# Relative-position logits stored head by head instead of interleaved by four, one band read per query tile, and a reordered path from the second job to the attention heads

## The chip, the cores and the metric

One Trainium2 chip, all 8 cores, one launch. Each core computes one half (256 tokens) of one of four sequences; the cores exchange nothing. The metric is the device time in microseconds of the slowest core. Five engines of a core matter here: TensorE (PE; its weight loads are PEld), VectorE (DVE), ScalarE (ACT), GpSimd (POOL) and SyncE (SP), which issues nearly all DMAs. They run their own instruction streams in order and meet only at semaphores.

## The reference, cut to what matters

```python
# x: [4, 512, 128]; ffn = 8 experts (hidden 352, top 2) plus a shared expert (hidden 192), SwiGLU
x = x + 0.5 * ffn(layernorm(x))
x = x + attn(layernorm(x))
x = x + 0.5 * ffn(layernorm(x))

# attn: 16 heads of 8 dimensions, with learned relative-position logits
logits = einsum('bhqd,bhkd->bhqk', q, k) * scale
logits = einsum('lbhd,hmd->lbhm', q4, used)        # [query, b, head, 2L-1], from rel_emb [16, 199, 8]
logits = logits.at[:, :, :pad_len].add(-NEG)       # beyond 99 positions: -1e8
logits = logits.at[:, :, -pad_len:].add(-NEG)
x = x.reshape(bh, L + 1, 2 * L - 1)                # the skew: row q is shifted by q
probs = softmax(logits + pos); out = probs @ v
```

Two things follow. A query sees only keys up to 99 positions away, so for a tile of 128 queries only 228 keys (first tile) or 328 keys (second tile) can matter. And each query has 199 relative logits per head which have to be shifted by the query's own number to line up with its keys. [...]

The batch index of the queries that feed the relative logits is scrambled by the reference's reshape: the queries of the relative logits belong to other tokens than those of the core's own half. The kernel calls these tokens "afar".

## The kernel before

**Jobs.** Each core runs three feed-forward jobs: job 0 over 356 columns (256 "afar" tokens and 100 tokens of halo), job 1 over its own 256 tokens, and, after attention, job 2 over the same 256 tokens. A job has 24 units of up to 128 hidden rows; each unit is one round: six matmuls "up" (L983 to L987: high and low parts of the weights by high and low parts of x), ACT's Silu (L825, `th`), DVE's product (L697, `g`), POOL's product with the gate weight (L549, `gc`), and, five rounds later, the matmul "down" (L1020). Units that are made of two experts' remainders need a `join` by ACT (L853) before POOL can weigh them. In each group of four experts the last unit is such a joined one.

**One list of steps.** `all_steps()` writes the order of all work by hand. Every engine walks the same list `STEPS` and issues its own part of each step; so the list sets each engine's queue, and a step that waits holds everything behind it on that engine. `warm` steps are transposes of the identity into a bank nobody reads: they only keep PE busy.

**Relative logits.** During job 1 PE computes 16 `piece`s (L1071; two heads each, 400 columns, for query tile 0 and then tile 1). ACT copies each from PSUM to the tile `rl` (L901). `rl` is laid out `[j, position, r]` with the four heads r of a group j interleaved, so that the copy writes, and everything later reads, one element every 16 bytes:

```python
return (rl[:, j, QL:QL + NREL, row:row + 2].rearrange("p w r -> p r w"), ...)   # piece_move, before
```

SP then writes `rl` to the DRAM scratch `rel_rows` with 8 DMAs of 460 KB (L500; rows of 3680 bytes, one per partition), each row shifted by one position against the one above. After the last of them it reads the skewed band back with 16 DMAs, 8 for each query tile, each for 16 partitions (L511; rows of up to 3440 bytes). Positions outside what is read are -1e8 because POOL has cleared the whole band tile beforehand: `clear`, once 2880 columns in round 0 and eight times 752 columns in rounds 20 to 32. The tile `band` holds the first-layer weights until then. Two POOL memsets (`pad`) set the margins in `rl`.

**From job 1 to the heads.** `drain 1` (ACT copies the sum out), `back 1` (PE turns it), `add 1` (DVE, L703), layer norm number 3 over both tiles together (`stat` L606, `variance` L612 and L614, `rsqrt` on POOL L536, `scale` L623), `turned 1` (PE L1036, ACT L866), `proj` q and k (PE L1045, ACT L887, DVE L714), `pick` (PE L1054/L1055 spreads the heads; ACT L893 copies q, DVE L720 copies k, in two halves of 8 heads), `v` (PE L1062, DVE L726), then the heads. PSUM banks 5 to 7 go round among these steps; each waits till the bank's last reader has left.

**Heads.** `head_steps()` runs 8 groups of 4 heads (4 groups per query tile) in a pipeline of three stages: in pass g, `dot` (PE L1092, 4 products q k) and `score` (DVE L740: PSUM logits plus band, with the row's maximum; `low` L748 on DVE for even heads and L570 on POOL for odd ones turns it into maximum minus logits); the transposes and exponentials of group g-1 (`turn`, PE L1105; `exp`, ACT L908); the products with v of group g-2 (`pv`, PE L1127). `dot` n waits for `score` n-4. Between them stand the asides of the finished tile 0: `oback`, `onorm` (pass 6), `oturn` (6), `oproj` (6), `oadd`, `stat`, `variance` (DVE, behind the scores of group 7), `rsqrt`, `scale`, and `flip` (PE, pass 8), which prepare tile 0's third layer norm. After the last exponential, ACT loads the Silu table (`function 2`, L831), and then copies the outputs (`keep`, L916) on which PE's `oback` (L1136) waits. The tail does the same for tile 1, padded with `warm` steps.

## Time and profile before

| what | value |
|---|---|
| time, median of 3 runs | 191.99 us (191.76 to 192.21) |
| profiled execution's own time | 192.32 us |
| its span, slowest core (core 1) | 190.5 us |
| spans of the 8 cores | 185.7 to 190.5 us |
| mean granted TensorE clock, core 1 | 0.924 |
| PE busy | 165.6 us (87%) |
| DVE busy | 96.5 us (51%) |
| ACT busy | 94.6 us (50%) |
| POOL busy | 85.8 us (45%) |

The span runs from the first to the last instruction of a core; the 1.8 us between it and the time lie around it. All moments below are microseconds from the span's start, on core 1 unless another core is named. In that execution the first 14 us wait for weights, jobs 0 and 1 fill 14 to 99, the path to the heads 99 to 109, the heads 109 to 150, the tail 150 to 156, and job 2 the rest. A busy PE is not a PE at its peak: the granted clock can be 1.0 (2.4 GHz) or 0.5 (1.2 GHz), and a window's mean lies between.

### The profile page before, as it was taken

How to read it: one execution, taken by the hardware profiler on the slowest of the kernel's cores; microseconds unless marked ns; L12 is line 12 of the kernel's file. 1: busy time of each engine (PE TensorE's matmuls, PEld its weight loads, DVE VectorE, ACT ScalarE, POOL GpSimd, SP SyncE). 2: the span in 40 equal slices, each digit the busy share in tenths (PEclk: the TensorE clock that was granted, in tenths of full speed). 3: DMA queues.
4: the chain of work that ended last, by engine and by line, in shares of the span. 5: the costliest groups of instructions: out<-in, count | busy, mean ns of one | idle time of the engine just before them, and what ended most of it. 6: DMA issues, size and time to landing. Idle time of an engine off the chain costs nothing.

```text
span 190.5 us, 3337 instructions; the slowest of 8 cores (185.7 to 190.5 us)
## 1 busy us (share of the span) xinstructions
PE 165.6 (87%) x1090; PEld 136.7 (72%) x1090; DVE 96.5 (51%) x279; ACT 94.6 (50%) x221; POOL 85.8 (45%) x117
## 2 busy tenths in 40 slices
PE   0395999999999999999996869999649789999992
PEld 0293988888888799877985735556426579999981
DVE  1428544746998384122315596797481139223331
ACT  3246257577844355999722424345235315464430
POOL 3283387747899765434413022132130010766560
PEclk9999589999999999999999995557996999999998
DMA  5999940000000000065699999000000000000000
GB/s 103 249 298 327 325 156 3 0 3 0 0 5 0 0 0 3 16 281 230 265 143 133 130 131 129 5 0 3 0 0 3 0 2 0 5 0 0 3 2 28
DMA packets 7009, 14.20 MB, mean 75 GB/s; under 512 B 976, under 2 KB 3856, under 8 KB 6864
## 3 DMA queue, kind: packets, MB, share of 16 engines
q1 hardware_dynamic: 6704, 13.88, 30.0%
q8 instruction: 9, 0.15, 0.4%
q10 hardware_dynamic: 288, 0.11, 0.2%
q14 instruction: 8, 0.07, 0.2%
HBM read 10.09 MB, written 3.90 MB: 73 GB/s over the span
## 4 chain that ended last, share of the span: by engine, by line
PE 68%; DVE 8%; issue 8%; ACT 5%; DMA 4%; SPq 3%; POOL 2%; DVEq 0%; ACTq 0%; POOLq 0%
PE bank L1020 16%; PE bank L983 10%; PE bank L987 9%; PE bank L984 9%; PE bank L1105 7%; DMA band<-w_in 4%; PE bank L1002 4%; PE bank L1127 3%; PE bank L1092 2%; ACT rl L901 2%; DVE weight L740 1%; PE bank L1071 1%; PE bank L1054 1%; DVE sc L740 1%; PE bank L948 1%
## 5 line engine op out<-in xcount | busy, mean ns | idle before, releaser
L549 POOL TENSOR_TENSOR g<-g,weight 128x256 f32<-128x256 f32 (+1 forms) x66 | 53.7, 832 | 42.8 <-DVE g L697 17.6
L983 PE MATMUL bank<-xhi,w_hi 128*128 128x256 f32 (+1 forms) x144 | 56.4, 392 | 3.3 <-DVE g L697 2.3
L697 DVE TENSOR_TENSOR g<-th,bank 128x256 f32<-128x256 f32 (+1 forms) x66 | 29.5, 452 | 45.2 <-ACT th L825 42.7
L825 ACT ACTIVATE th<-bank 128x256 f32<-128x256 f32 (+1 forms) x72 | 29.8, 418 | 39.4 <-PE bank L987 37.8
L1020 PE MATMUL bank<-g,w 128*128 128x256 f32 (+1 forms) x144 | 47.5, 415 | 0.1
L987 PE MATMUL bank<-xlo,w_hi 128*128 128x256 f32 (+1 forms) x144 | 44.2, 307 | 0.0
L984 PE MATMUL bank<-xhi,w_lo 128*128 128x256 f32 (+1 forms) x144 | 44.1, 306 | 0.0
L983 PEld LDWEIGHTS bank<-xhi,w_hi 128*128 128x128 f32 x144 | 28.3, 197 | 8.3 <-DVE g L697 2.8
L984 PEld LDWEIGHTS bank<-xhi,w_lo 128*128 128x128 f32 x144 | 28.3, 197 | 3.3 <-issue 0.4
L987 PEld LDWEIGHTS bank<-xlo,w_hi 128*128 128x128 f32 x144 | 28.0, 194 | 0.1
L1020 PEld LDWEIGHTS bank<-g,w 128*128 128x128 f32 x144 | 22.7, 191 | 1.6 <-POOL g L549 0.8
L908 ACT ACTIVATE g<-bank 128x256 f32<-128x256 f32 (+1 forms) x32 | 13.4, 437 | 18.0 <-PE bank L1105 17.1
L536 POOL TENSOR_TENSOR rstd<-ve,mhalf 128x3 f32<-128x3 f32 (+2 forms) x6 | 4.2, 708 | 22.4 <-DVE ve L614 22.4
L740 DVE CUSTOM_DVE_ANT_0 weight<-bank,band 128x328 f32<-128x328 f32 x16 | 11.3, 747 | 5.5 <-PE bank L1092 5.5
L901 ACT COPY rl<-bank 128x398 f32<-128x398 f32 x16 | 12.8, 915 | 0.1
L570 POOL TENSOR_SCALAR weight<-weight,smax 128x328 f32<-128x328 f32 x8 | 4.9, 613 | 14.7 <-DVE smax L740 14.7
L960 PE MATMUL bank<-ident,xn 128*128 128x128 f32 x7 | 1.9, 351 | 10.7 <-DVE xn L623 10.6
L1127 PE MATMUL bank<-g,v 128*32 128x128 f32 (+1 forms) x160 | 11.0, 359 | 0.0
L1002 PE MATMUL bank<-ident,spread 128*128 128x128 f32 x56 | 10.7, 288 | 0.0
L948 PE MATMUL bank<-ident 128*128 128x128 f32 x77 | 10.6, 274 | 0.0
L570 POOL TENSOR_SCALAR sc<-sc,smax 128x228 f32<-128x228 f32 x8 | 3.8, 475 | 14.9 <-DVE smax L740 14.9
L799 ACT CAST w_hi<-band 128x384 fp32r<-128x384 f32 (+3 forms) x16 | 7.7, 507 | 4.7 <-DMA band<-w_in 4.6
(104 smaller groups left out, 226.3 us busy)
## 6 DMA issues: line engine op xcount, KB each, us to landing
rel_rows<-rl SPq DMA_DIRECT2D x8, 460.0 KB, 2.9
band<-rel_rows SPq DMA_DIRECT2D x9, 215.0 KB, 13.5
band<-w_in SPq DMA_DIRECT2D x10, 192.0 KB, 6.9
sc<-pick_in SPq DMA_DIRECT2D x1, 1024.0 KB, 11.7
w<-w_in SPq DMA_DIRECT2D x2, 384.0 KB, 8.2
band<-w_in SPq DMA_DIRECT2D x2, 256.0 KB, 7.7
w<-w_in SPq DMA_DIRECT2D x1, 512.0 KB, 9.7
band<-w_in SPq DMA_DIRECT2D x2, 224.0 KB, 8.8
```

Of the source, the lines that this page charges most:

```text
L549: nc.gpsimd.tensor_tensor(gc[0:m, at, 0:w], g[0:m, n % G_RING, 0:w], weight[0:m, UNITS[u][0][0], 0:w], ALU.mult).then_inc(s_gc, 1)
L697: nc.vector.tensor_tensor(to, th[0:m, n % TH_RING, 0:w], h3, ALU.mult).then_inc(s_g, 1)
L740: nc.vector.tensor_tensor_reduce(scored(n), bank[:, DOT_BANK + n % ROWS_OF_HEADS, 0:count], skew[qt][:, h // 4, :, h % 4], 1.0, -3e38, ALU ...
L825: nc.scalar.activation(th[0:m, n % TH_RING, 0:w], bank[0:m, b1, c1:c1 + w], ACT.Silu).then_inc(s_th, 1)
L901: nc.scalar.copy(*piece_move(m)).then_inc(s_rl, 1)
L908: nc.scalar.activation(pT[:, n % PT_RING, 0:w], bank[:, TURN_BANK + n % 2, 0:w], ACT.Exp, scale=-1.0).then_inc(s_pT, 1)
L983: mm(out, hi_w[:, cols], hi_x, start=True, stop=False)
L984: mm(out, lo_w[:, cols], hi_x, start=False, stop=False)
L987: ins = mm(out, hi_w[:, cols], lo_x, start=False, stop=True)
L1002: ins = nc.tensor.transpose(bank[:, b, i * P:(i + 1) * P], comb[:, i, e:e + 1].broadcast_to([P, P]), ident[:])
L1020: mm(bank[:, Y_BANK, 0:w], w2[0:m, u, :], hidden, start=(u == 0), stop=(u == NU - 1)).then_inc(s_y, 1)
L1127: ins = mm(bank[VW * row:VW * (row + 1), O_BANK[part], j * P:(j + 1) * P], v[0:m, kt, n % H, :], pT[0:m, n % PT_RING, kt * P:(kt + 1) * P] ...
```

## The change

- **Layout.** `rl` becomes `[head, position]`, contiguous in position. Each of the 8 write DMAs carries four heads as separate rows of 796 bytes (4 for each partition). The band tile becomes `[head, key]`, so `score` reads 228 or 328 adjacent elements where it read every fourth.
- **Band read.** The scratch rows get margins of 128 positions on either side of each head. SP fills them with -1e8 by four DMAs of 1 MB (rows of 512 bytes) from a constant that POOL sets at the start, right behind the weight loads in SP's order. The band is read with one DMA per query tile over all 128 partitions: 2048 rows of 912 bytes (1.87 MB), then 2048 rows of 1312 bytes (2.69 MB). The 16 reads (3.08 MB), all `clear` steps, and `pad` are gone.
- **Copies.** Odd pieces are copied by DVE, even ones by ACT, each with its own semaphore.
- **Units.** In the second group of four experts the last joined unit is moved one place ahead, so that a job's last weighed unit is a plain one.
- **Path to the heads.** 1 `warm` transpose instead of 3 in each of the five last rounds of job 1; layer norms for the two own tiles one after the other (numbers 3 and 4; the later ones become 5 and 6); `proj` and `pick` with k ahead of q; 8, 12, 4 and 9 `warm` transposes along the way; `v` of the own tiles moved behind the first group's `dot` and `score`, with 8 `warm`s; POOL's addition `xb` and the fill of tile 1's score margins moved behind groups 2 and 1.
- **Table load.** `function 2` is moved from behind the last exponential to behind `oturned` of the tail.

```diff
-NORMS = [JOBS[0], JOBS[1], JOBS[0], JOBS[1]] + [(t,) for t in JOBS[2]]
+NORMS = [JOBS[0], JOBS[1], JOBS[0]] + [(t,) for t in JOBS[1]] + [(t,) for t in JOBS[2]]
...
-            UNITS += [[(e0 + i - 1, 2 * P, REST), (e0 + 3, 2 * P + (i - 1) * THIRD, THIRD)]]
+            UNITS.insert(len(UNITS) - (e0 + i == E - 1), [(e0 + i - 1, 2 * P, REST), (e0 + 3, 2 * P + (i - 1) * THIRD, THIRD)])
...
-GROUP = 16
-QL = GROUP
-QP = QL + NREL + QL - 1
+PAD = P
+QP = PAD + NREL + PAD
 ROW = H * QP
-QS = P * (ROW + 4)
-QW = NREL + GROUP
+QS = P * (ROW + 1)
...
+            steps += {0: [("v", 1), ("warm", 8, COOL_BANK)], 1: [("fill", 1)], 2: [("xb",)]}.get(g, [])
...
-                steps += [("function", 2)] if n + 2 == QT * H else []
...
-    tail = [("oback", *KEEPS[2]), ("onorm", *KEEPS[2]), ("oturn", last), ("oturned", last), ("oproj", last), ("oadd", last),
+    tail = [("oback", *KEEPS[2]), ("onorm", *KEEPS[2]), ("oturn", last), ("oturned", last), ("function", 2), ("oproj", last), ("oadd", last),
...
-    spread_out([("clear", i + 1) for i in range(CLEAR_PARTS)], rounds, 20, 20 + 13)
...
-        rounds[i].append(("warm", 3, DOT_BANK, 2 * NU - 3))
+        rounds[i].append(("warm", 1, DOT_BANK, 2 * NU - 3))
...
-    steps += [("drain", 1), ("function", 1), ("warm", 3, DOT_BANK), ("back", 1), ("warm", 6, DOT_BANK)] + [("add", 1, t) for t in JOBS[1]]
-    steps += [("stat", 3, t) for t in JOBS[1]] + [("variance", 3), ("warm", 6, DOT_BANK)] + [("rsqrt", 3), ("warm", 6, DOT_BANK)]
-    steps += [("scale", 3), ("warm", 2, DOT_BANK), ("turned", 1), ("warm", 4, DOT_BANK)]
-    steps += [("proj", "q"), ("proj", "k"), ("warm", 2, DOT_BANK)]
-    steps += [("pick", what, half) for half in range(2) for what in ("q", "k")] + [("v", 1), ("warm", 3, DOT_BANK)]
+    steps += [("drain", 1), ("function", 1), ("warm", 3, DOT_BANK), ("back", 1), ("warm", 8, DOT_BANK)]
+    for n, t in ((3, 0), (4, 1)):
+        steps += [("add", 1, t), ("stat", n, t), ("variance", n), ("rsqrt", n)]
+    steps += [("warm", 12, DOT_BANK), ("scale", 3), ("scale", 4), ("turned", 1), ("warm", 4, DOT_BANK), ("proj", "k"), ("proj", "q"), ("warm", 9, DOT_BANK)]
+    steps += [("pick", what, half) for half in range(2) for what in ("k", "q")]
...
-        skew = [... .rearrange("p (j w r) -> p j w r", j=NJ, r=4) ...]
+        skew = [... .rearrange("p (h w) -> p h w", h=H) ...]
...
-            return (rl[:, j, QL:QL + NREL, row:row + 2].rearrange("p w r -> p r w"),
+            return (rl[:, 4 * j + row:4 * j + row + 2, :],
...
+            sp.wait_ge(s_neg, 1)
+            for qt in range(QT):
+                for c0 in (0, PAD + NREL):
+                    dst = bass.AP(scratch.tensor, scratch.offset + qt * QS + c0, [[ROW + 1, P], [QP, H], [1, PAD]])
+                    sp.dma_start(dst, band[:, 2 * WUP:2 * WUP + H * PAD].rearrange("p (h w) -> p h w", h=H)).then_inc(s_pad, 16)
             for qt in range(QT):
                 for j in range(NJ):
-                    sp.wait_ge(s_rl, qt * PAIRS + 2 * j + 2)
-                    dst = bass.AP(scratch.tensor, scratch.offset + qt * QS + j * 4 * QP, [[ROW + 4, P], [1, 4 * QP]])
+                    for copied in s_rl:
+                        sp.wait_ge(copied, qt * NJ + j + 1)
+                    dst = bass.AP(scratch.tensor, scratch.offset + qt * QS + 4 * j * QP + PAD, [[ROW + 1, P], [QP, 4], [1, NREL]])
+                    sp.dma_start(dst, rl[:, 4 * j:4 * j + 4, :]).then_inc(s_rw[qt][j], 16)
...
-                for a in range(P // GROUP):
-                    c0 = max(GROUP * a, WIN_AT[qt])
-                    width = GROUP * a + QW - c0
-                    src = bass.AP(scratch.tensor, scratch.offset + qt * QS + GROUP * a * (ROW + 4) + 4 * (QL - 1 + c0 - GROUP * a),
-                                  [[ROW, GROUP], [4 * QP, NJ], [1, 4 * width]])
-                    dst = skew[qt][GROUP * a:GROUP * (a + 1), :, c0 - WIN_AT[qt]:c0 - WIN_AT[qt] + width, :]
-                    sp.dma_start(dst.rearrange("p j w r -> p j (w r)"), src).then_inc(s_sk[qt], 16)
+                src = bass.AP(scratch.tensor, scratch.offset + qt * QS + PAD - 1 + WIN_AT[qt], [[ROW, P], [QP, H], [1, KEYS[qt][1]]])
+                sp.dma_start(skew[qt], src).then_inc(s_sk[qt], 16)
...
+            nc.gpsimd.memset(band[:, 2 * WUP:2 * WUP + H * PAD], NEG).then_inc(s_neg, 1)
             nc.gpsimd.memset(v[:], 1.0).then_inc(s_ones, 1)
...
+            def piece(m):
+                if m % 2:
+                    if m >= PAIRS:
+                        dve.wait_ge(s_rw[m // PAIRS - 1][m % PAIRS // 2], 16)
+                    dve.wait_ge(s_r, m + 1)
+                    nc.vector.tensor_scalar(*piece_move(m), 1.0, None, ALU.mult).then_inc(s_rl[1], 1)
...
-                                               skew[qt][:, h // 4, :, h % 4], 1.0, -3e38, ALU.add, ALU.max,
+                                               skew[qt][:, h, :], 1.0, -3e38, ALU.add, ALU.max,
```

## Rows read from the trace of the kernel before

**Rows 1.** The page: the chain that ended last, by engine.
```profile
PE 68%; DVE 8%; issue 8%; ACT 5%; DMA 4%; SPq 3%; POOL 2%; DVEq 0%; ACTq 0%; POOLq 0%
```

**Rows 2.** The cores: span and mean granted clock of the fastest.
```profile
core 3: 185.7 us, clock 0.966
```

**Rows 3.** Windows of core 1: stretch, length, busy us of PE, PEld, DVE, ACT, POOL, clock, DMA share, GB/s.
```profile
16.00:24.00 8.00, 5.67 (x23) 5.24 (x22) 5.33 (x17) 2.59 (x6) 1.76 (x2) 0.64 1.01 323
...
110.00:113.50 3.50, 2.10 (x9) 1.22 (x10) 3.50 (x15) 0.51 (x2) 0.97 (x3) 1.00 1.04 131
114.00:130.00 16.00, 16.00 (x110) 9.52 (x108) 12.47 (x45) 6.54 (x17) 4.27 (x9) 0.50 0.33 43
...
131.00:149.00 18.00, 12.05 (x136) 8.53 (x132) 8.69 (x28) 8.41 (x19) 3.01 (x5) 0.91 0.00 1
```

**Rows 4.** The same of core 3.
```profile
115.00:138.00 23.00, 18.04 (x197) 11.30 (x196) 19.52 (x67) 10.03 (x26) 7.38 (x13) 1.00 0.12 16
```

**Rows 5.** PE on core 1, the up matmuls that start rounds: with pieces, then without (job 2).
```profile
77.97 0.28 PE L983 MATMUL bank<-xhi,w_hi 128*128 128x256 f32 x1
...
92.15 0.34 PE L983 MATMUL bank<-xhi,w_hi 128*128 128x256 f32 x1
...
180.28 0.47 PE L983 MATMUL bank<-xhi,w_hi 128*128 128x256 f32 x1
...
181.42 0.47 PE L983 MATMUL bank<-xhi,w_hi 128*128 128x256 f32 x1
```

**Rows 6.** Instruction groups by shape, core 1: count, busy us, mean ns of one.
```profile
L901 ACT COPY rl<-bank 128x398 f32<-128x398 f32 x16 | 12.8, 915 | 0.1
...
L893 ACT CAST q_afar<-bank 128x512 fp32r<-128x512 f32 x2 | 1.1, 589 | 0.5 <-PE bank L1055 0.5
...
L740 DVE CUSTOM_DVE_ANT_0 weight<-bank,band 128x328 f32<-128x328 f32 x16 | 11.3, 747 | 5.5 <-PE bank L1092 5.5
...
L740 DVE CUSTOM_DVE_ANT_0 sc<-bank,band 128x228 f32<-128x228 f32 x16 | 8.3, 559 | 2.0 <-PE bank L1092 1.9
...
L697 DVE TENSOR_TENSOR g<-th,bank 128x256 f32<-128x256 f32 x44 | 18.2, 419 | 32.6 <-ACT th L825 32.5
L697 DVE TENSOR_TENSOR g<-th,bank 128x356 f32<-128x356 f32 x22 | 11.3, 519 | 12.5 <-ACT th L825 10.2 <-POOL g L549 2.3
```

**Rows 7.** Core 1 in order of time, from job 1's end to the heads.
```profile
99.79 2.35 PE L948 MATMUL bank<-ident 128*128 128x128 f32 x20
...
102.24 1.13 DVE L623 TENSOR_SCALAR xn<-x,mv,rstd 128x128 f32<-128x128 f32 x2 [0.88 <-POOL rstd L536]
...
109.38 0.38 PE L1092 MATMUL bank<-k,q 32*128 32x228 f32 x4
...
112.51 0.66 PE L1105 MATMUL bank<-ident,sc 128*128 128x128 f32 x4
```

**Rows 8.** PE on core 1 in the heads and behind them.
```profile
118.41 0.56 PE L1092 MATMUL bank<-k,q 32*128 32x228 f32 x4
...
122.17 0.65 PE L1092 MATMUL bank<-k,q 32*128 32x328 f32 x4
...
149.05 0.55 PE L1136 MATMUL bank<-ident,oT 128*128 128x128 f32 x3 [0.84 <-ACT oT L916]
```

**Rows 9.** PE on core 3 in the heads, at the full clock.
```profile
117.17 0.66 PE L1105 MATMUL bank<-ident,sc 128*128 128x128 f32 x4
...
118.15 0.71 PE L1105 MATMUL bank<-ident,sc 128*128 128x128 f32 x4
...
132.49 0.87 PE L1105 MATMUL bank<-ident,weight 128*128 128x128 f32 x6
...
133.85 0.87 PE L1105 MATMUL bank<-ident,weight 128*128 128x128 f32 x6
...
138.26 0.30 PE L960 MATMUL bank<-ident,xn 128*128 128x128 f32 x1 [2.97 <-DVE xn L623]
```

**Rows 10.** SP's queue on core 1: start, length, the 16 band reads.
```profile
93.79 10.04 SPq L511 DMA_DIRECT2D band<-rel_rows  x16
```

More of the change, by code:

```diff
@@ L99 @@
 GROUPS = QT * H // ROWS_OF_HEADS
-FILLS = sum((k0 > 0) + (k0 + count < KEY_TILES[qt] * P) for qt, (k0, count) in enumerate(KEYS))
-CLEAR_PARTS = 8
-CLEAR_AT = [(2 * WUP, BAND_AT[-1])] + [(2 * WUP * i // CLEAR_PARTS, 2 * WUP * (i + 1) // CLEAR_PARTS) for i in range(CLEAR_PARTS)]
+FILLS = [sum((k0 > 0) + (k0 + count < KEY_TILES[qt] * P) for qt, (k0, count) in enumerate(KEYS[:n + 1])) for n in range(QT)]
 VW = 32
@@ L228, in put @@
             rounds[i].append(kind)
-    put((0, ("clear", 0)), (5, ("stat", 1, 0)), (6, ("stat", 1, 1)), (7, ("variance", 1)), (10, ("rsqrt", 1)), (11, ("scale", 1)),
+    put((5, ("stat", 1, 0)), (6, ("stat", 1, 1)), (7, ("variance", 1)), (10, ("rsqrt", 1)), (11, ("scale", 1)),
         (12, ("flip", 1)), (12, ("flip_high", 1)), (13, ("flip_low", 1)), (13, ("whole", 1)),
         (16, ("relr", 0)), (18, ("relr", 1)), (20, ("relr", 2)), *[(21 + i, ("relr", 3 + i)) for i in range(4)],
-        *[(13 + 2 * i, ("pick_of", i)) for i in range(NJ + 1)], (30, ("pad",)))
-    spread_out([("clear", i + 1) for i in range(CLEAR_PARTS)], rounds, 20, 20 + 13)
+        *[(13 + 2 * i, ("pick_of", i)) for i in range(NJ + 1)], (24, ("fill", 0)))
     end = NU + DOWN_LAG
@@ L265 @@
 MISC_KINDS = ("flip", "gates", "spread", "back", "turned", "proj", "pick", "v", "piece")
-MISC = [step for step in in_order(*MISC_KINDS) if step != ("flip", 4)]
+MISC = [step for step in in_order(*MISC_KINDS) if step != ("flip", 5)]
 COMBS, JOINS, PROJS, PICKS, ADDS = (in_order(kind) for kind in ("spread", "join", "proj", "pick", "add"))
@@ L342, in build_program @@
         w1 = band[:, 0:WUP]; w3 = band[:, WUP:2 * WUP]
-        skew = [band[:, BAND_AT[qt]:BAND_AT[qt + 1]].rearrange("p (j w r) -> p j w r", j=NJ, r=4) for qt in range(QT)]
+        skew = [band[:, BAND_AT[qt]:BAND_AT[qt + 1]].rearrange("p (h w) -> p h w", h=H) for qt in range(QT)]
         small = sb("small", [P, SMALL_AT[-1]])
@@ L550, in weigh @@
                                         ALU.mult).then_inc(s_gc, 1)
-            def pad():
-                pool.wait_ge(s_relr, 7)
-                nc.gpsimd.memset(rl[:, :, 0:QL, :], NEG).then_inc(s_pad, 1)
-                nc.gpsimd.memset(rl[:, :, QL + NREL:QP, :], NEG).then_inc(s_pad, 1)
-            def clear(i):
-                if i == 1:
-                    for done in s_wlo:
-                        pool.wait_ge(done, len(PARTS))
-                nc.gpsimd.memset(band[:, CLEAR_AT[i][0]:CLEAR_AT[i][1]], NEG).then_inc(s_neg, 1)
             def low(n):
@@ L586, in _ @@
                     weigh(*i)
-                if kind == "pad":
-                    pad()
-                    pool.wait_ge(s_pick_of, NJ)
-                    fill(0)
-                if kind == "clear":
-                    clear(*i)
+                if kind == "fill":
+                    if i[0] == 0:
+                        pool.wait_ge(s_pick_of, NJ)
+                    fill(*i)
+                if kind == "xb":
+                    pool.wait_ge(s_wide, 16)
+                    pool.wait_ge(s_add, len(JOBS[0]) + len(JOBS[1]))
+                    nc.gpsimd.tensor_tensor(xb[:], x[:, 0:QT, :], bp.unsqueeze(1).broadcast_to([P, QT, D]), ALU.add).then_inc(s_xb, 1)
                 if kind == "low" and i[0] % 2:
@@ L784, in _ @@
             steps = {"low_part": low_weights, "stat": stat, "variance": variance, "scale": scale, "flip_low": flip, "gating": gating,
-                     "hidden": hidden, "add": add, "proj": proj, "pick": pick, "relr": relr_steps, "v": values, "score": score, "low": low, "onorm": onorm, "oadd": oproj}
+                     "hidden": hidden, "add": add, "proj": proj, "pick": pick, "piece": piece, "relr": relr_steps, "v": values, "score": score, "low": low, "onorm": onorm, "oadd": oproj}
             for kind, *i in STEPS:
@@ L1032, in turned @@
                 b = free_bank("turned", i)
[L1033 to L1036 removed]
+                tiles = [(2, a) for a in range(len(NORMS[2]))] if i == 0 else [(3, 0), (4, 0)]
+                for a, (n, at) in enumerate(tiles):
+                    pe.wait_ge(s_xn, tiles_before(n + 1))
+                    ins = nc.tensor.transpose(bank[:, b, a * P:(a + 1) * P], xn[:, n % 2, at, :], ident[:])
                 ins.then_inc(s_tr2, 1)
@@ L1074, in left_by_misc @@
             def left_by_misc(b):
-                held = [step for step in MISC[:MISC.index(("flip", 5))] if misc_bank(*step) == b]
+                held = [step for step in MISC[:MISC.index(("flip", 6))] if misc_bank(*step) == b]
                 left_bank(pe, held[-1])
```

68 lines of the change are left out of this document (29 added, 39 removed).

## The prediction

> **What bounds the kernel now.** I read the cores first, then the chain of waits, then windows by stage. The chain lies on PE for most of the span [rows 1], so the question for every edit is whether PE waits there or runs at its own pace. Jobs 0 and 2 are PE without gaps; the change touches little in them. The changed places are the rounds with pieces, the path to the heads, and the heads. In the heads two things bound. On core 1 the granted clock is 0.50 from 114 to 130, with PE busy all of it; in the 3.5 us ahead of the fall PE was busy 2.10 us, waiting for scores, while DVE was busy all of it [rows 3]. On core 3, which has the full clock from 115 to 138, DVE is busy 19.5 of 23 us and PE 18.0 [rows 4]: at the full clock DVE's scores pace the heads. Core 3's span is 4.8 us under core 1's 190.5 [rows 2]. So the slowest core is bound by PE at 1.2 GHz, the fastest by DVE. The sum is made against core 1 and the profiled execution's 192.32 us, which is 0.33 above the median.
>
> **Piece copies.** Eight rounds with pieces take 92.15 - 77.97 = 14.18 us [rows 5], 1.77 each, and a plain round 1.14 (181.42 - 180.28). A strided copy on ACT takes 915 ns for 398 elements, a contiguous one 589 ns for 512 [rows 6]. With half the copies gone and the rest contiguous (under 589 ns), ACT has some 1.0 us of work a round, and DVE gets one piece: its rows of 419 ns at 256 and 519 at 356 give 1.0 ns an element, so about 0.56 for 398, beside 0.42 for the product: 1.0 us. PE then paces: eight times 1.14 is 9.1, 14 pieces of 400 columns at 0.17 (2.4 GHz) 2.4, and the halo's projection and pick 0.6: 12.1. Gain 2.1; bounds 0 (PE's own wait of which I see only part) to 2.5. What hides DVE's 8 copies is its idle time behind `th`; if it were gone, they cost up to 0.56 each round, 4.5.
>
> **Clears, pads, units.** Removing POOL's nine memsets gives nothing: they lie beside rounds that PE paces. The new memset at the start lies ahead of the first weights' arrival. The four pad DMAs (4.2 MB) stand behind the weights on SP and have 50 us of an idle queue; cover gone, at 131 GB/s they would take 32 us, still under it. The unit order frees POOL's last product from waiting for ACT's join; PE's four last products of job 2 then start 0.2 earlier. In job 1 they are hidden by PE's own steps.
>
> **Path to the heads.** Twenty `warm` transposes take 2.35 us, and one 0.11 [rows 7]. Two fewer in each of four rounds ahead of the last `down` gives 0.9. The two norms in turn: the second tile's chain now starts behind the first tile's instead of side by side with it, which costs; the two `scale`s, 1.13 us next to POOL's `xb` [rows 7], leave only the second on the path, without `xb` beside it, which gives some 0.7. Net gain 0.2 (bounds -0.5, if the whole of a tile's chain is added, and 0.7, if none is). The first dots stood behind `v`, three `warm`s and the last pick; now they follow the last pick: gain 1.0 (0.5 to 1.2). DVE's `v` (0.42) moves behind the first four scores, where group 1's dots have to wait for it only in part. Together 2.1.
>
> **Scores.** The disputed price. A score takes 559 ns for 228 elements and 747 for 328: 1.88 ns an element [rows 6]. Plain two-operand DVE work takes 1.00 ns an element. ACT's strided copy, too, takes near twice a contiguous one's time per element. The two have one thing in common: one side steps by 16 bytes. Bounds: the operation is itself slow and nothing changes (0), or it falls to 1.0 ns, which is 0.20 less at 228 and 0.29 less at 328, 7.8 us of DVE over 32 scores. I take the latter, since 1.88 ns is no whole number of the plain operation's step, and as a strided write on ACT costs nearly the same 1.7 to 2.0 ns. The Trainium skill (SBUF — State Buffer, in its section on the DMA port swizzle) says that SBUF has lines of 16 bytes and that each access which crosses to a new line pays; every access of the old layout does, none but every fourth of the new. By that rule the score falls as I take it.
>
> **Heads.** With scores at 0.28 and 0.39 back to back and two lows a group (an estimate of 0.25 to 0.3 each, contiguous in SBUF), DVE needs 1.6 us for a group of tile 0 and 2.2 for one of tile 1. At the full clock PE needs 0.98 for a pair of tile 0's heads and 1.36 for one of tile 1's, transposes and products with v [rows 9], plus 0.4 of dots: 2.35 and 3.1 a group. PE now paces. From the first transpose: rest of pass 1, 1.25; passes 2 to 4, 7.0; pass 5, 2.8; pass 6 with `oback`, 3.6; pass 7 with `oproj`, 3.4; pass 8, 2.9; pass 9, 1.6: 22.5. Two stalls stay: `oturn` behind `onorm` behind the scores of group 6 (2.2 of scores and 0.5 of `onorm` against 1.8 of PE's own work, so 0.9), and `flip` behind group 7's (2.97 before [rows 9], 1.1 less with the scores, so 1.9). Sum 25.3. Core 1 takes from 112.51 [rows 7] to 150.1, where the products behind the `oback` of 149.05 end [rows 8]: 37.6. The difference is 12.2, rounded down. It has three parts: half clock 4, scores 7, and the table load. That load stands ahead of the `keep` that PE waits for, 0.84 [rows 8]; in its new place ACT has nothing to do until `flip`, with PE's, DVE's and POOL's steps of a whole norm between. The stretch from the first dot to the first transpose, 3.13 [rows 7], shortens by 0.9 with the scores.
>
> All this has the full clock in it. Before the fall PE was three-fifths busy, much of that dots of 32 rows [rows 3]. Now 8 `warm`s and `v` fill the same place, and dots wait less. I take the first fall as gone. The `flip` stall is likelier to bring a later one: core 1's mean of 0.91 over 131 to 149 [rows 3] is 3.2 us at 0.50, and there is more PE work in so long a stretch now. I add back 1.5 for that.
>
> **Band.** The copies end some 2 us earlier, and with them SP's first read, before at 93.79 [rows 10]: near 91.5. The old reads (3.08 MB) went at 131 GB/s with the DMA engines full; the weights, in rows of 1536 bytes over 128 partitions, at 323 GB/s [rows 3]. At 323 the new reads (1.87 and 2.69 MB) are in at 97 and 106; they are needed near 105 and 113. At 131 they are in at 106 and 126. I take near 250, nearer the weights since rows and partitions are like theirs, so they are hidden. The Trainium skill (SBUF — State Buffer, the DMA port swizzle) says that 16 partitions reach only a quarter of the ports, and gives 104 GB/s for them against 328 for 128 partitions; by it the old rate was the ports' and the new would be near 328. The Trainium skill (DMA: Bandwidth & Descriptors, how a descriptor splits) says, against the change, that a row which does not start on 256 bytes also fetches the bytes from there to its start, on average an eighth of 912; no row here shows that.
>
> **Sum.** 2.1 (pieces) + 2.1 (path) + 0.9 (first scores) + 12.2 (heads) + 0.2 (job 2) = 17.5, less 1.5 for a late fall: 16.0. 192.32 - 16.0 = 176.3; against the median, 176.0.
>
> **Rivals.**
> *The score is slow in itself* (0.2). For it: it is a custom operation with an accumulator, and no contiguous one is in the trace. Then DVE paces at 2.45 and 3.3 a group as on core 3; what is left in the heads is the clock and the table load, 5.1 instead of 12.2, and none of 0.9: 183 (to 188 if the clock falls too).
> *The fall stays with fast scores* (0.15). On core 1 a group of tile 0 takes 122.17 - 118.41 = 3.76 at half clock [rows 8] against 2.35. Some 16 us at 0.50 hold four groups and cost 6 to 7: 182.
> *The band comes late, and the kernel is slower* (0.05). Short rows at odd addresses may move slower than long ones. At 131 GB/s tile 1's scores wait 13 us and 3 us of gain are left: 189. The sign turns when the second read lands 16 us late, at 129: 4.55 MB in 37.5 us, below 121 GB/s. Against it: the weights' 323.
>
> **How the numbers follow.** The forecast has 0.57, the three rivals 0.40, the rest small things. The forecast's own range is 173 to 179.5. The range 173 to 185 takes in the persistent clock and most of the slow score, and leaves some 0.2 out. A measurement of this kernel can tell 0.2% from no change; faster by more 0.94, within 0.02, slower 0.04.
>
> **What would show it.** L901's successor under 0.55 us on ACT and near 0.56 on DVE, rounds with pieces near 1.5 us; the score at 0.36 and 0.46 us and 1.0 ns an element; clock 1.00 in the first half of the heads on all cores; band reads landed ahead of the first score; first dot near 105, last product near 133; no wait of `oback` for the table load. I am wrong if the score's rows stay at 559 and 747, if DVE waits for a DMA at either tile's first score, or if PE is at 0.50 for over 5 us in the heads.

## The result, and the profile after

The changed kernel takes 198.99 us (median of 4 runs, 197.56 to 200.08) against 192.1 us (191.76 to 193.4) of the kernel before in the same comparison: ratio 1.034, 95% interval 1.025 to 1.044. It is slower; I had forecast 176.0 us, and a slower kernel with a chance of 0.04. Its profiled execution took 198.03 us, with a span of 196.0 us on core 2, the core of all rows of after below. In some executions the cores of one die show a lower granted clock than the others and the time is longer; every ratio below compares executions without that, a time is the median of all.

The page of the profile after: the chain by engine and then by line, and the transfers of the logits with their KB and us from issue to landing (a KB here is 1024 bytes).

```profile
PE 59%; DMA 25%; DVE 6%; SPq 4%; issue 2%; ACT 2%; POOL 1%; DVEq 0%; ACTq 0%
PE bank L1004 16%; DMA rel_rows<-rl 11%; DMA band<-rel_rows 9%; PE bank L967 9%; PE bank L971 8%; PE bank L968 8%; PE bank L1089 5%; DMA band<-w_in 4%; PE bank L986 3%; PE bank L1111 3%; PE bank L1076 2%; SPq L500 1%; SPq L481 1%; DVE weight L725 1%; SPq L482 1%
...
rel_rows<-band SPq DMA_DIRECT2D x4, 1024.0 KB, 47.2
rel_rows<-rl SPq DMA_DIRECT2D x8, 398.0 KB, 18.6
band<-rel_rows SPq DMA_DIRECT2D x1, 2624.0 KB, 14.4
band<-rel_rows SPq DMA_DIRECT2D x1, 1824.0 KB, 18.6
```

The kernel before, core 1: the same view of its stores, and SP's queue.

```profile
rel_rows<-rl SPq DMA_DIRECT2D x8, 460.0 KB, 2.9
...
79.96 13.65 SPq L500 DMA_DIRECT2D rel_rows<-rl  x8
```

DMA had 4% of the chain before [rows 1] and has 25% now. Of these 25 points 11 are a store of the logits that the chain waits for, and 9 the band. A store of 398 KB takes 18.6 us from issue to landing, where one of 460 KB took 2.9.

Waits (engine, line, what for: us in all, times, longest), and SP's own queue (start, length):

```profile
ACT rl L885 <- DMA rel_rows<-rl: 20.1, 4, 13.4
DVE rl L705 <- DMA rel_rows<-rl: 18.9, 4, 13.3
...
PE bank L1055 <- ACT rl L885: 13.2, 2, 12.6
...
DVE sc L725 <- DMA band<-rel_rows: 5.1, 1, 5.1
```

```profile
15.39 43.94 SPq L494 DMA_DIRECT2D rel_rows<-band  x4
75.68 29.63 SPq L500 DMA_DIRECT2D rel_rows<-rl  x8
105.54 13.61 SPq L508 DMA_DIRECT2D band<-rel_rows  x2
```

Windows (columns as in [rows 3]):

```profile
30.00:45.00 15.00, 14.87 (x82) 12.74 (x82) 8.69 (x21) 10.37 (x23) 10.64 (x12) 1.00 1.26 78
45.00:60.00 15.00, 15.00 (x88) 12.55 (x87) 11.76 (x25) 8.11 (x20) 9.36 (x10) 1.00 1.24 70
60.00:76.00 16.00, 16.00 (x112) 14.53 (x111) 8.65 (x25) 9.43 (x25) 7.34 (x11) 1.00 1.17 75
76.00:93.00 17.00, 6.29 (x43) 5.73 (x41) 3.13 (x7) 3.13 (x8) 4.22 (x6) 0.81 1.09 100
93.00:99.00 6.00, 4.07 (x15) 3.87 (x16) 2.31 (x5) 1.89 (x5) 0.73 (x1) 0.50 0.50 101
125.00:135.00 10.00, 9.94 (x80) 6.01 (x81) 7.16 (x38) 4.37 (x13) 4.86 (x11) 0.70 0.62 192
```

Read the last two columns of the first three windows together: the DMA engines are full (share 1.17 to 1.26) and move 70 to 78 GB/s. That is the four pad stores of 1 MB, which reach just up to the first store of the logits, issued at 75.68: at 76 all but some 0.2 of their 4.2 MB have moved. From 76 on the same full engines move 100 GB/s, soon of the logits alone. The second tile's pieces need the slots of the first tile's, so the copies wait, PE waits for a bank (12.6 us in one piece), its clock falls to 0.50, and the first band read is issued 11.8 us later than before (105.54 against 93.79 [rows 10]).

The instruction costs came out near the forecast. The rows by shape answer to [rows 6]:

```profile
L725 DVE CUSTOM_DVE_ANT_0 weight<-bank,band 128x328 f32<-128x328 f32 x16 | 7.3, 495 | 3.8 <-PE bank L1076 3.8
L725 DVE CUSTOM_DVE_ANT_0 sc<-bank,band 128x228 f32<-128x228 f32 x16 | 5.7, 391 | 7.4 <-DMA band<-rel_rows 5.1 <-PE bank L1076 2.3
L705 DVE TENSOR_SCALAR rl<-bank 128x398 f32<-128x398 f32 x8 | 4.6, 569 | 18.9 <-DMA rel_rows<-rl 18.9
L885 ACT COPY rl<-bank 128x398 f32<-128x398 f32 x8 | 3.9, 494 | 20.7 <-DMA rel_rows<-rl 20.1 <-PE bank L1055 0.5
```

The score fell from 747 to 495 ns and from 559 to 391, (495 - 391) / 100 = 1.04 ns an element (forecast 0.46 us, 0.36 us and 1.0 ns); the ACT copy from 915 to 494 ns (forecast under 550). All of it is spent on waiting. PE in order of time, the first two groups of dots and the first transposes, shows where it stands still a second time:

```profile
118.85 0.38 PE L1076 MATMUL bank<-k,q 32*128 32x228 f32 x4
...
124.68 1.66 PE L1076 MATMUL bank<-k,q 32*128 32x228 f32 x4 [3.94 <-DVE smax L725]
126.27 2.28 PE L1089 MATMUL bank<-ident,sc 128*128 128x128 f32 x8
```

### The profile page after: what moved, and what is told of

Same layout as the page of the kernel before. It is cut to its first block, busy times and chain, and to the rows that moved or that the text cites. A ratio compares the mean times of both kernels' runs of the same rounds, so it can differ in the third digit from the quotient of the medians.

```text
span 196.0 us, 3323 instructions; the slowest of 8 cores (190.7 to 196.0 us)
## 1 busy us (share of the span) xinstructions
PE 161.0 (82%) x1092; PEld 135.5 (69%) x1092; DVE 91.5 (47%) x288; ACT 86.6 (44%) x213; POOL 79.9 (41%) x108
## 4 chain that ended last, share of the span: by engine, by line
PE 59%; DMA 25%; DVE 6%; SPq 4%; issue 2%; ACT 2%; POOL 1%; DVEq 0%; ACTq 0%
PE bank L1004 16%; DMA rel_rows<-rl 11%; DMA band<-rel_rows 9%; PE bank L967 9%; PE bank L971 8%; PE bank L968 8%; PE bank L1089 5%; DMA band<-w_in 4%; PE bank L986 3%; PE bank L1111 3%; PE bank L1076 2%; SPq L500 1%; SPq L481 1%; DVE weight L725 1%; SPq L482 1%
## 5 line engine op out<-in xcount | busy, mean ns | idle before, releaser
L967 PEld LDWEIGHTS bank<-xhi,w_hi 128*128 128x128 f32 x144 | 28.5, 198 | 6.6 <-DVE g L675 1.6
L971 PEld LDWEIGHTS bank<-xlo,w_hi 128*128 128x128 f32 x144 | 28.5, 198 | 0.1
L892 ACT ACTIVATE g<-bank 128x256 f32<-128x256 f32 (+1 forms) x32 | 12.7, 436 | 16.7 <-PE bank L1089 16.3
L1055 PE MATMUL bank<-relr,q_afar 128*128 128x400 f32 x16 | 6.8, 502 | 13.2 <-ACT rl L885 13.2
L534 POOL TENSOR_TENSOR rstd<-ve,mhalf 128x1 f32<-128x1 f32 (+2 forms) x7 | 4.7, 672 | 21.5 <-DVE ve L592 21.5
L1055 PEld LDWEIGHTS bank<-relr,q_afar 128*128 128x128 f32 x16 | 3.5, 225 | 14.5 <-ACT rl L885 13.9
L705 DVE TENSOR_SCALAR rl<-bank 128x398 f32<-128x398 f32 x8 | 4.6, 569 | 18.9 <-DMA rel_rows<-rl 18.9
L885 ACT COPY rl<-bank 128x398 f32<-128x398 f32 x8 | 3.9, 494 | 20.7 <-DMA rel_rows<-rl 20.1
L529 POOL TENSOR_TENSOR w_lo<-band,w_hi 128x384 fp32r<-128x384 f32 (+3 forms) x8 | 8.5, 1069 | 5.4 <-ACT w_hi L784 5.4
L986 PE MATMUL bank<-ident,spread 128*128 128x128 f32 x56 | 10.0, 272 | 0.0
## 6 DMA issues: line engine op xcount, KB each, us to landing
rel_rows<-rl SPq DMA_DIRECT2D x8, 398.0 KB, 18.6
band<-rel_rows SPq DMA_DIRECT2D x1, 1824.0 KB, 18.6
```

The costliest lines, as they stand in the source:

```text
L892: nc.scalar.activation(pT[:, n % PT_RING, 0:w], bank[:, TURN_BANK + n % 2, 0:w], ACT.Exp, scale=-1.0).then_inc(s_pT, 1)
L967: mm(out, hi_w[:, cols], hi_x, start=True, stop=False)
L971: ins = mm(out, hi_w[:, cols], lo_x, start=False, stop=True)
L986: ins = nc.tensor.transpose(bank[:, b, i * P:(i + 1) * P], comb[:, i, e:e + 1].broadcast_to([P, P]), ident[:])
L1055: mm(bank[:, b, 0:2 * RW], q_afar[:, j, qt * P:(qt + 1) * P], relr[:, j, row:row + 2, :], start=True, stop=True).then_inc(s_r, 1)
```

## The experiments

Ratios are to the kernel before, timed on the same chip in the same rounds, with 95% intervals. The edits are shown cut to what matters.

**What a store costs.** Six extra stores, one after the other, in the kernel before.

```diff
+sp.dma_start(bass.AP(probe.tensor, probe.offset, [[7281, P], [455, 16], [1, 128]]), heads)   # (1); (2) 8192, 512; (3) 7284, 456
...
+sp.dma_start(bass.AP(probe.tensor, probe.offset, [[7281, P], [1, 2048]]), probe_in[:, 0:2048])   # (4); (5) 8192; (6) 8 rows of 199 elements every 455
```

> The kernel before, with six stores from SBUF to an unused DRAM tensor put on SP's queue behind the loads, each waiting for the one ahead of it to land: (1) 1 MB in rows of 512 bytes, the changed kernel's pad store with its odd addresses, (2) the same with every row at a multiple of 512 bytes, (3) the same at multiples of 16 bytes, (4) 1 MB in rows of 8192 bytes at odd addresses, (5) the same aligned, (6) 0.8 MB, 8 rows of 796 bytes a partition at odd addresses. Theory 'alignment': (1) and (6) take about 14 and 10 us, (2) and (3) under 5, (4) under 4 since only the ends of a row are odd. Theory 'short rows': (1), (2) and (3) all take about 14 us, (4) and (5) under 4. Theory 'traffic beside it' (the changed kernel's stores were slow because of what else ran): all six under 5 us.

SP's queue on core 2; each store is issued when the one before has landed, so the difference of two starts is the time of one:

```profile
28.68 0.38 SPq L504 DMA_DIRECT2D probe<-w  x1
46.19 0.64 SPq L506 DMA_DIRECT2D probe<-w  x1
53.85 0.38 SPq L508 DMA_DIRECT2D probe<-w  x1
66.91 0.33 SPq L510 DMA_DIRECT2D probe<-w  x1
71.92 0.33 SPq L512 DMA_DIRECT2D probe<-w  x1
76.46 0.37 SPq L514 DMA_DIRECT2D probe<-w  x1
```

1 MB each: 512-byte rows at any 4-byte position 17.5 us, at multiples of 2048 bytes 7.7, at multiples of 16 bytes 13.1; 8192-byte rows at any position 5.0, at multiples of their length 4.5. (6), 0.8 MB in 796-byte rows at any 4-byte position, landed after 10.6. Neither theory holds whole: position costs more than half of (1), but (2) and (3) are far above 5. The pad stores' row is the slowest of all. What (2) owes to its length and what to its grid of 2048 bytes this probe can't tell; the geometry run below bears on it.

**Only the fill in long rows.** Eight contiguous stores of a masking value over the whole scratch take the place of the four pad stores.

> The changed kernel with its four pad stores replaced: eight stores in rows of 8192 bytes (the last of 904) set the whole scratch (7.5 MB) to -1e8 and land before the first relative logits are stored; those are still stored in rows of 796 bytes at odd addresses. Theory 'the short pad stores cost it all': the fill is over by 50 us, pieces no longer wait, about 177 to 180 us. Theory 'stores of 796 bytes are as slow as those of 512': the fill is over in time, but each store of 398 KB takes 4 to 5 us, pieces wait for the landing, the band comes late: 184 to 192 us.

198.62 us, ratio 1.033 (1.029 to 1.038): nothing gained, and above both of my ranges. The row of SP's queue says why, with the fill over long before:

```profile
76.60 21.96 SPq L503 DMA_DIRECT2D rel_rows<-rl  x8
```

The copies still waited 12.5 us (ACT) and 11.2 (DVE) for the stores, the first score 7.7 for the band. So the pads are not the cause by themselves: the stores of the logits, in rows of 796 bytes, are as slow for their own part.

**Long rows for everything.** The margins kept in the ring of pieces, so that four heads go out as one row of 5232 bytes; three slots instead of four.

```diff
-dst = bass.AP(..., [[ROW + 1, P], [QP, 4], [1, NREL]])
+dst = bass.AP(..., [[ROW + 1, P], [1, 4 * QP]])        # QP = PAD + NREL = 327
```

> The changed kernel with the -1e8 margins inside the SBUF tile of the relative logits, so that each of the 8 stores writes one row of 5232 bytes a partition (670 KB), and no pad stores; the tile holds 12 heads instead of 16. Theory 'only the short stores were wrong, the rest of the prediction holds': 175 to 179 us, scores at 0.40 us, PE paces the heads. Rival 'the layout gives little in the heads, the clock falls anyway': 183 to 188 us. Rival 'the rest of the change costs too': above 190 us.

185.39 us, ratio 0.959 (0.954 to 0.965), though the stores carry 670 KB each instead of 398. That is more than the 175 to 179 I expected: on core 7 the copies still waited 7.2 us (ACT) and 5.5 (DVE) for a slot, and the first score 2.0 for the band.

**The order half alone.** The kernel before with the steps from job 2's start to the heads as changed, and none of the layout.

> The kernel before with only the edits of the order: unit order, split norms, k ahead of q, warm counts, v behind the first scores, xb and the fill moved, the table load moved. Layout, clears, copies and band reads as before. By the prediction's terms: 2.1 (path) + 0.8 (table load) + 0.2 (job 2) = 3.1 us faster, 189 us, and up to 3 more if the 8 warm transposes keep the clock up. Rival 'the order edits cost': 192 us or more.

189.97 us, ratio 0.988 (0.983 to 0.994). The first dot comes at 106.43 on the slowest core, 2.95 us earlier than before [rows 7]. The clock's first fall stays: seven of the eight cores fall between 108 and 116, core 4 at 120. Core 5:

```profile
112.00:116.00 4.00, 4.00 (x33) 2.25 (x30) 2.17 (x9) 1.57 (x5) 1.55 (x3) 0.50 1.03 130
```

**The stores made cheap, nothing else.** The changed kernel without the pad stores, and four heads' 796 elements as one row. It leaves out part of the computation: the masking margins, and the scores get other elements than their own logits.

> The changed kernel with the price of its stores taken out and nothing else touched: the eight pad stores (4 MB in 512-byte rows) are left out, and the eight stores of the logits put down one partition's 796 elements of four heads as one row of 3184 bytes; the two band reads fetch as many bytes in as many rows as before, from that packed layout. Leaves out part of the computation: the scores get other elements than their relative logits, and none of the masking values of the margin. If the short rows of the stores alone cost the time between forecast and result, the gap closes: 176 to 180 us (ratio 0.92 to 0.935), no wait of the copies for a store above 1 us, each store landed within 3 us, the band there before the first dot. Rival, the gains of the heads and of the path were themselves forecast too large, and the stores hid that: above 184 us with the stores fast all the same.

178.78 us (178.39 to 179.26), ratio 0.930 (0.924 to 0.937), and on no core do the copies, PE or the first score wait for a transfer of the logits. 199.0 - 178.8 = 20.2 us is the price of the stores, by itself (by the two ratios, 0.104 of 192, the same).

**Three edits of the long-row version.** Store rows of a partition from a multiple of 512 bytes on; the old order of steps; all copies on ACT.

> The long-row version (margins kept in the ring of pieces, one store of 5232-byte rows for four heads) with one number changed: the scratch row of a partition is lengthened so that every partition's row begins at a multiple of 512 bytes. If alignment matters for long rows too, each store is faster by a tenth or more (the 8192-byte rows of the store probe: 5.0 us odd, 4.5 us aligned for 1 MB), the copies wait less for a free slot, and the time falls by 0.5 to 1.5 us from the 185.4 us of the long-row version. Rival, with long rows the bytes alone set the time of a store: within 0.3% of it (185 to 186 us).

> The long-row version with the order of steps from the second job to the heads as it was before the change: the layout half alone. If the two halves add up, it gives the 185.4 us of the long-row version plus the 2.6 us that the order half gave by itself, 188 us (ratio 0.976). Rival, with the long rows the band's arrival sets the first score and the shorter path is in its shadow: 185 to 186.5 us, no slower than the long-row version, with a wait of the first score for the band that is shorter by as much as the path is longer.

> The long-row version with all sixteen copies of the logits on ScalarE, none on VectorE. If taking turns is what shortens the stretch of the copies, each round of two copies takes 2 x 0.5 us on one engine that also has the activations of the second job, and the time rises by 0.5 to 1.5 us (186 to 187 us). Rival, the stretch runs at the pace of the transfers, so who copies makes no difference: within 0.3% of 185.4 us.

186.05 us, 0.953 (0.942 to 0.964): the interval holds both theories, and 185.39 too; inconclusive. 189.3 us, 0.977 (0.965 to 0.990): close to the sum of the halves (188). 186.12 us, 0.968 (0.958 to 0.979) against 0.959 (0.954 to 0.965): the intervals overlap, so what the turn-taking is worth was not shown. The second also shows the fall of the clock with fast scores and the old path, on three of the eight cores (0, 2 and 6); the other five stay at 1.00 up to 128. Core 2:

```profile
112.00:116.00 4.00, 4.00 (x30) 2.13 (x28) 1.85 (x10) 2.23 (x6) 0.95 (x2) 0.50 0.69 228
```

**Fewer bytes.** Margin G of 32, 16 or 64 elements instead of 128, P/G band reads a tile, the band cleared ahead as in the kernel before.

```diff
-src = bass.AP(..., [[ROW, P], [QP, H], [1, KEYS[qt][1]]])
+for a in range(P // GROUP):
+    src = bass.AP(..., [[ROW, GROUP], [QP, H], [1, width]])      # width at most NREL + GROUP
```

> The long-row version with a margin of 32 elements instead of 128: the ring holds four slots of 231-element rows (3696 bytes a store row, 473 KB a store instead of 670), each tile's band is fetched in four reads of 32 partitions, and what lies outside the windows is masked ahead in SBUF by the clears of the kernel before. If the long-row version is held by the bytes that its stores carry (8 x 670 KB at about 100 KB a microsecond slower than the copies come), the copies wait under 1 us in all, the band is there before the first dot, and the time lies 1 to 3 us above the version whose stores were made cheap: 179.5 to 182 us, ratio 0.932 to 0.945. Rival, more and smaller reads or the clears on GpSimd take back what the bytes give: 184 us or more.

> The same with a margin of 16 (3440-byte store rows, 440 KB a store, eight reads of 16 partitions a tile, as in the kernel before, but head by head: read rows of at most 860 bytes instead of 3440). If bytes decide, it equals the margin of 32 within 0.4%. Rival, the number of reads and the short read rows decide: slower than the margin of 32 by over 1 us, with the band landed later.

> The same with a margin of 64 (4208-byte store rows, 539 KB a store, two reads a tile, three slots for want of room in SBUF). If bytes decide, it lies between the margins of 32 and 128: 181 to 184 us, with 1 to 5 us of waits of the copies for a slot. Rival, fewer reads win: no slower than the margin of 32.

> The long-row version (margin of 128) with one wait added on SP: the second tile's band read is issued only when the first tile's has landed. In the long-row version the two reads share the queues and land together, 15 to 16 us after issue, and the first score waits 2 us for the smaller one. If that wait is on the path, the first tile's band (1.9 MB) lands 7 to 8 us after issue, the first score waits for nothing, and the time falls by 1 to 2 us (183.5 to 184.5 us). Rival, the copies' waits for slots have already delayed the path behind them and the first score is bound by the dot: within 0.3% of 185.4 us.

Margin 32: 178.03 us, ratio 0.928 (0.922 to 0.934), faster than the 179.5 to 182 I expected. Margin 64: 182.37, 0.953 (0.944 to 0.962), between the two as bytes say; its copies waited 4.8 us (ACT) and 3.5 (DVE) for slots. Margin 16 carries the fewest bytes and takes 185.39 us, 0.965 (0.960 to 0.971): the rival holds. Its second tile's first score waits, and a half clock follows:

```profile
DVE weight L743 <- DMA band<-rel_rows: 4.3, 1, 4.3
```

```profile
108.00:112.00 4.00, 3.75 (x40) 2.25 (x38) 3.58 (x20) 2.64 (x8) 2.32 (x7) 1.00 1.18 134
116.00:120.00 4.00, 1.38 (x11) 0.60 (x10) 1.64 (x8) 0.53 (x2) 0.61 (x1) 0.89 0.05 5
120.00:130.00 10.00, 9.81 (x62) 6.85 (x63) 5.92 (x26) 3.79 (x8) 3.05 (x5) 0.53 0.01 2
```

From 100 to 112 us, in windows of 4 us, full DMA engines moved 133 to 146 GB/s with reads of 16 partitions, 181 to 200 with reads of 32 and 202 to 207 with reads of 64. The kernel before, with 16 partitions and rows four times as long, had 131 [rows 3]: so the length of the read rows isn't what holds the margin of 16. Whether it is the 16 partitions or the number of reads wasn't tried apart. The Trainium skill (SBUF — State Buffer, on the DMA port swizzle) says that 32 and 64 consecutive partitions reach the same half of the ports and 16 a quarter; the order agrees here, and the middle two are nearly equal. Its 104 GB/s for 16 is below what is measured, with several such reads in flight. Making the second read wait for the first (187.1 us, 0.975, 0.966 to 0.984) missed, and its premise was wrong: in the long-row version the two don't land together. The first is issued at 94.7 and lands after 15.8 us, the second at 104.1 and lands after 15.0. With the wait, the first landed after 14.2 us, hardly sooner; SP stood 5.2 us before issuing the second, and the first score of tile 1 stood 4.3 us.

**Length, start or end of a row.** The probe again, with rows of the logits' own length.

> The kernel before with six extra stores to an unused tensor, one after the other, each issued when the one before has landed: (1) 8 rows a partition of 796 bytes at any 4-byte position, 0.81 MB; (2) the same rows beginning at multiples of 64 bytes; (3) rows of 832 bytes, 13 blocks of 64, at multiples of 64; (4) rows of 796 bytes at multiples of 2048; (5) 2 rows a partition of 3184 bytes at any position; (6) the same at multiples of 4096. If partly written blocks are what costs, (1) takes 9 to 11 us, (2) and (4) a half to two thirds of it, (3) 4 to 5 us, (5) and (6) within 1 us of (3). Rival, the length decides: (1) to (4) alike at 8 us or more, (5) and (6) under 5 us.

Core 7:

```profile
29.09 0.38 SPq L506 DMA_DIRECT2D probe<-w  x1
37.21 0.37 SPq L508 DMA_DIRECT2D probe<-w  x1
43.01 0.36 SPq L510 DMA_DIRECT2D probe<-w  x1
47.02 0.36 SPq L512 DMA_DIRECT2D probe<-w  x1
52.82 0.36 SPq L514 DMA_DIRECT2D probe<-w  x1
56.81 0.36 SPq L516 DMA_DIRECT2D probe<-w  x1
```

(1) 796 bytes anywhere 8.1 us, (2) from multiples of 64 bytes 5.8, (3) 832 bytes from and to such multiples 4.0, with more bytes, (4) 796 from multiples of 2048 5.8, (5) 3184 anywhere 4.0. (6), 3184 from multiples of 4096, landed after 4.0. Each of the 1024 rows costs 1.8 us / 1024 = 1.8 ns for ending inside a block and 2.3 for starting inside one. Core 7 is the quickest in (2), (3) and (5). The others show (1) 7.6 to 9.0, (2) 5.9 to 6.8, (3) 4.1 to 4.5, (4) 5.7 to 8.2, (5) 4.5 to 5.4; start and end cost 1.7 to 2.4 ns on every core. On six of the seven (4) is 0.65 to 1.8 us slower than (2): a grid of 2048 bytes buys nothing over 64 and mostly costs. The same rows as (1) took 10.6 us as (6) of the first probe; why is open.

**In the kernel.** The long fill, and the rows of the logits from multiples of 64 bytes; then also 832 bytes wide.

> The changed kernel with the whole scratch filled in long rows ahead, as in the earlier run that came out at 198.6 us, and the scratch laid out so that every 796-byte row of the logits begins at a multiple of 64 bytes (it still ends inside a block). If partly written blocks are the price, half of them are gone: 186 to 193 us, the eight stores issued over 14 to 18 us instead of 22. Rival, the length decides: 197 to 199 us, as before.

> The same, and each row of the logits lengthened by nine masking elements to 832 bytes, so that it begins and ends at a multiple of 64 bytes. If partly written blocks are the price, none is left: 179 to 184 us, a store landed within 4 us, no waits of the copies above 2 us in all. Rival, the length decides: 196 to 199 us.

185.53 us, 0.966 (0.959 to 0.973), and 178.43 us (175.44 to 178.63; timed again below). Both lie just under what I expected if partly written blocks are the price, and far under the rival's 196 or more. Last, the changed kernel with this geometry as its only edit, pad stores kept, and the version with the fill again:

```diff
-QP = PAD + NREL + PAD
-ROW = H * QP
+RLW = NREL + 9
+QP = PAD + RLW + PAD
+ROW = H * QP + 15
...
-dst = bass.AP(..., [[ROW + 1, P], [QP, 4], [1, NREL]])
+dst = bass.AP(..., [[ROW + 1, P], [QP, 4], [1, RLW]])
...
+nc.gpsimd.memset(rl[:, :, NREL:RLW], NEG).then_inc(s_tail, 1)
```

> The changed kernel with the geometry of its scratch alone changed: rows of the logits 208 elements wide instead of 199 (832 bytes, 13 blocks of 64), a head every 464 elements instead of 455, a partition every 7440 instead of 7281. Every row of every store, the pads' too, begins and ends at a multiple of 64 bytes; the four pad stores stay. If the positions of the rows are the whole cause, the pad stores take 7 to 8 us each (7.7 us in the store probe) and end before 62 us, the stores of the logits land in 3 us, and the time is that of the version with the long fill: 176.5 to 179.5 us. Rival, the pads in short rows still reach into the logits' stores: 182 us or more.

> The version with the long fill and 832-byte rows once more, for its interval: 176 to 179 us, ratio 0.92 to 0.935. Rival, its first time was a lucky one: above 180 us.

Here the "..." leave out the pads' second column, which follows the new width, and the waits. Geometry alone: 178.64 us (177.84 to 178.93), ratio 0.930 (0.926 to 0.934). With the fill: 179.05 us, 0.928 (0.923 to 0.933). These two and the margin of 32 can't be told apart, and each beats both kernels. From the page of the geometry run (177.84 us, core 4): the span in 40 slices of 4.4 us, busy tenths of the DMA engines and GB/s; then its transfers and SP's queue.

```profile
DMA  4799999997000000008777999000000000000000
GB/s 103 176 298 296 315 314 312 269 272 183 2 0 6 0 0 0 0 4 285 263 220 158 234 295 355 11 0 4 0 6 0 0 0 4 0 2 4 0 0 30
...
rel_rows<-band SPq DMA_DIRECT2D x4, 1024.0 KB, 14.6
rel_rows<-rl SPq DMA_DIRECT2D x8, 416.0 KB, 2.9
```

```profile
78.57 11.10 SPq L502 DMA_DIRECT2D rel_rows<-rl  x8
89.91 5.23 SPq L510 DMA_DIRECT2D band<-rel_rows  x2
```

The stores land in 2.9 us instead of 18.6, and the eight go out in 11.1 us, which is the pace of the copies. DMA has 5% of the chain.

The pads ran better than I expected (7 to 8 us each). The eighth and ninth slice, 30.8 to 39.6 us, hold nothing but pad stores: full engines move 269 and 272 GB/s, or 3.9 us for 1 MB, in the same 512-byte rows that gave 70 to 78 at any 4-byte position. So most of the 7.7 us of the first probe isn't the rows' length; the grid of 2048 bytes, slower in the second probe too, is the likely cause. In these streams a row end inside a block costs 2.3 to 2.7 ns (13.4 to 15.0 us less 3.9, over 4096 ends). Length counts too, but less: the long fill of 8192-byte rows moved 358 GB/s from 30 to 44 us.

## Why the prediction was wrong

**The step that failed** is the pace of the stores, in two places. The first is "Piece copies": it counts only ACT, DVE and PE, and puts the eight stores of the logits at nothing. At one store a round of the forecast (12.1 / 8 = 1.51 us), 398 KB (407,552 bytes) need 270 GB/s. Before, a store of 460 KB left every 1.90 us (eight from 79.96 to 93.29), 248 GB/s, in rows of 3680 bytes, and landed in 2.9 us. After, full engines moved 100. The second is "Clears, pads, units": the pad stores "have 50 us of an idle queue; cover gone, at 131 GB/s they would take 32 us, still under it". That bound came from the nearest rows, and those were reads of long rows; the stores were short rows at any 4-byte position and ran at 70 to 78 GB/s, so that they took until about 76 us. Of the two, the second cost nothing by itself: with the fill in long rows the time was 198.62 us against 198.99. What the pads would cost beside stores on whole blocks, had they stayed at odd positions, wasn't run.

The third rival, "short rows at odd addresses may move slower than long ones", named the right cause and the right sign, but for the reads alone, and priced it at 0.05. The reads weren't it: in the geometry run, with the same row lengths at any 4-byte position, the last three slices with full engines have 234, 295 and 355 GB/s, and no core waited for the band. That bears out the forecast's "near 250". A slower kernel for this cause was in the prediction; that it came through the stores was not.

The Trainium skill (DMA: Bandwidth & Descriptors, Specifications) puts the least size for full rate at 512 bytes. Here rows of exactly 512 bytes moved at 70 to 78 GB/s and at 269 to 272, and rows of 796 bytes at 100; the measurements decide, and what decides in them is where rows begin and end.

**What the stores cost, in order of time.** The slowest core of after stands against that of the geometry run: first dot 118.85 against 105.00, 13.9 us; first transpose 126.27 against 107.51, 4.9 more, for the band; end of the span 196.0 against 176.0, 1.2 more, where the clock of 0.70 over 125 to 135 lies. Sum 20.0.

**The other terms**, read where the stores no longer hide them. PE of the geometry run:

```profile
77.62 0.28 PE L972 MATMUL bank<-xhi,w_hi 128*128 128x256 f32 x1
...
89.91 0.35 PE L972 MATMUL bank<-xhi,w_hi 128*128 128x256 f32 x1
...
105.00 0.38 PE L1081 MATMUL bank<-k,q 32*128 32x228 f32 x4
...
107.51 0.66 PE L1094 MATMUL bank<-ident,sc 128*128 128x128 f32 x4
...
116.12 0.79 PE L1081 MATMUL bank<-k,q 32*128 32x328 f32 x4
...
129.71 0.42 PE L949 MATMUL bank<-ident,xn 128*128 128x128 f32 x1 [1.94 <-DVE xn L606]
...
135.39 0.63 PE L1116 MATMUL bank<-g,v 128*32 128x128 f32 x12
```

- Pieces: forecast 2.1. The eight rounds take 89.91 - 77.62 = 12.29 us against 14.18 [rows 5]: 1.9, and start 0.35 earlier.
- Path: forecast 2.1. From there to the first dot are 105.00 - 89.91 = 15.09 us against 109.38 - 92.15 = 17.23 [rows 5, 7]: 2.1. Together 4.4, first dot "near 105" at 105.00.
- First scores: forecast 0.9; from first dot to first transpose 2.51 instead of 3.13, 0.6.
- Heads: forecast 12.2 less 1.5 for a late fall, 10.7. From 107.51 to 135.96, where the last products end, are 28.5 against 37.6: 9.1. "PE now paces" holds: PE is busy for 7.00 of the 7 us from 109 to 116. Passes 2 to 4 take 116.12 - 109.06 = 7.06, forecast 7.0; the `flip` stall is 1.94, forecast 1.9. Missed are the rest of pass 1, 1.55 against 1.25, and passes 5 and 6, which take 8.5 with their stalls, forecast 7.3. `oback` waits for no table load, as forecast.
- The two clocks: the first fall is gone (1.00 over 104 to 120 on all eight cores; before, all eight fall by 116), and the late one is there (0.84 over 130 to 140 on core 4, 1.6 us of lost clock, forecast 1.5). "8 `warm`s and `v` fill the same place, and dots wait less": neither half is enough for all cores. With the new path and slow scores all eight fall, with fast scores and the old path three of eight.
- Sum: 4.4 + 0.6 + 9.1 = 14.1 of 192.32 - 177.84 = 14.5 (forecast 16.0). The sum was 1.5 us too large once the stores are out of it; the result was 23 us off with them.

That the score is slow in itself is refuted. With fast scores and the new path a fall ahead of 124 was seen only on cores where the band came late; with the margin of 32, core 2 fell to 0.50 over 108 to 112 behind a wait of 1.6 us for it.

## What to carry to other kernels

When a change rewrites a transfer, write down the rate that each transfer needs at the pace of its producer, and count the rows' ends, not the bytes alone. Make every row of a store to DRAM begin and end on a multiple of 64 bytes, even at the price of some useless bytes. A slot ring turns a slow store into a wait of the engine that fills it, then of PE, then of the clock; so a queue that looks idle is no cover until its rate for that very pattern is known. Where no row of the profile has the pattern, a few stores to an unused tensor, each behind the landing of the last, price it.
